# A two-graph GNN and mixture-of-experts kernel: another load order, the first norm applied behind the projection, and one set of masks written by TensorE

## The edit

It has these parts, and the lists of steps of all engines are written anew around them.

- The load of the first half of A's adjacency is issued ahead of the two loads of B's x. The small identity is no longer loaded but cast on the chip, and the loads of `later` (its first part) and `w0up` change places.
- In layer 0, TensorE turns x itself, not the normed x. The mean is taken out by weights multiplied once by the identity less 1/128 (`centre_near`, `centre_own`), and 1/std is multiplied on behind the projection, in the copies of `neighbours` and in `own`.
- Units 0 to 7 (the first half of A) have no `far`. The products start the bank, and then `take_out` adds one bfloat16 product, 128 by 256, of a mask matrix and the turned one-hot choice. The sign of these units isn't turned. Units 6 and 7 have one product of zeros more, on the other half of their bank.
- ScalarE's and VectorE's steps for this: `mask_weights`, `centering`, copies of the two centred weights, and the one-hot choice.

```diff
+        def sign_of(l, g, h):
+
+
+            return -1.0 if l == 1 and (g, h) != (A, 0) else 1.0
+
+        def spread_of(g, h):
+
+            return h if g == A else h + 1
+
...
             load_x(eng, A, 1)
+            load_adj(eng, A, 0)
             load_x(eng, B, 0)
             load_x(eng, B, 1)
-            load_adj(eng, A, 0)
             load_adj(eng, A, 1)
+            load(eng, later[:, 0:EARLY_N], later_d[:, 0:EARLY_N], early_in)
             load(eng, raw_0up[:, :], w0up_d, w0up_in)
-            load(eng, later[:, 0:EARLY_N], later_d[:, 0:EARLY_N], early_in)
-            load(eng, ident_b, consts_d[:, 0:P], choice_in)
...
             def turn(l, g, h):
 
                 need("ident_in", ident_in, 16)
                 if (l, g) == (2, A):
                     need("scores_ok", scores_ok, 1)
-                eng.wait_ge(xn_ok[g], l * HALVES + h + 1)
+                if l == 0:
+                    eng.wait_ge(x_in[h][g], 16)
+
+                else:
+                    eng.wait_ge(xn_ok[g], (l - 1) * HALVES + h + 1)
                 for t in range(HT):
-                    last = nc.tensor.transpose(spot(g, h)[:, t * P:(t + 1) * P], xn[g][:, h * HT + t, :],
-                                               col("ident"))
+                    last = nc.tensor.transpose(spot(g, h)[:, t * P:(t + 1) * P],
+                                               (xn if l else xs)[g][:, h * HT + t, :], col("ident"))
                 last.then_inc(xt_ps[g], 1)
 
+            def centre_near():
+
+                eng.wait_ge(centre_ok, 1)
+                mm(up[1][:, 0:D], centre[:, :], col("wg0", 0, D), start=False, stop=True, skip_group_check=True).then_inc(near_ps, 1)
+
+            def centre_own():
+                need("first_in", first_in, 16)
+                eng.wait_ge(centre_ok, 1)
+                mm(up[0][:, 0:D], centre[:, :], col("wg0", D, 2 * D), start=False, stop=True, skip_group_check=True).then_inc(own_ps, 1)
+
             def project0(g, h):
 
+                need("near_ok", near_ok, 1)
                 eng.wait_ge(xt_ok[g], h + 1)
                 for t in range(h * HT, (h + 1) * HT):
-                    last = mm(tiles[g][:, t, 0:D], xt[g][:, t * P:(t + 1) * P], col("wg0", 0, D), start=True, stop=True)
+                    last = mm(tiles[g][:, t, 0:D], xt[g][:, t * P:(t + 1) * P], wg0[:, 0:D], start=True, stop=True)
                 last.then_inc(y_ps[g], 1)
 
             def project_own(g):
 
-                need("first_in", first_in, 16)
+                need("own_ok", own_ok, 1)
                 need(f"xt_ok{g}", xt_ok[g], HALVES)
                 for t in range(NT):
-                    last = mm(tr[g][:, t * D:(t + 1) * D], xt[g][:, t * P:(t + 1) * P], col("wg0", D, 2 * D),
+                    last = mm(tr[g][:, t * D:(t + 1) * D], xt[g][:, t * P:(t + 1) * P], wg0[:, D:2 * D],
                               start=True, stop=True)
                 last.then_inc(z_ps[g], 1)
 
...
+            def turn_first_choice():
+                need("ident_b_ok", ident_b_ok, 1)
+                eng.wait_ge(first_choice, 1)
+                for t in range(HT):
+                    last = nc.tensor.transpose(spot(A, 0).bitcast(BF16)[:, t * P:(t + 1) * P], sel0_first[:, t, :],
+                                               ident_b)
+                last.then_inc(first_choice_ps, 1)
+
...
             def up_products(n):
                 kind, g, u, h = UNITS[n]
                 at = part_of(n)[0]
+                if FAR_FIRST <= n and kind == "K":
+                    need("far_ok", far_ok, n - FAR_FIRST + 1)
+                elif n >= 2:
+                    eng.wait_ge(hid_ok, n - 1)
                 if kind == "K":
-
-                    need("far_ok", far_ok, n + 1)
                     need(f"xt_lo{g}", xt_lo[g], h + 1)
                     need("w0up_ok", w0up_ok, u // CUT0_UNITS + 1)
                 else:
-                    eng.wait_ge(hid_ok, n - 1)
                     need(f"xt_lo{g}", xt_lo[g], 2 * HALVES)
                     need("w1up_ok", w1up_ok, u // CUT_UNITS + 1)
                 w = w0up if kind == "K" else w1up
-                three(up[n % 2][:, at], [w[:, u * P:(u + 1) * P] for w in w],
-                      [x[g][:, at] for x in (xt_h, xt_l)], kind == "F", True).then_inc(up_ps, 1)
+                last = three(up[n % 2][:, at], [w[:, u * P:(u + 1) * P] for w in w],
+                             [x[g][:, at] for x in (xt_h, xt_l)], kind == "F" or n < FAR_FIRST, n >= FAR_FIRST)
+                if n >= FAR_FIRST:
+                    last.then_inc(up_ps, 1)
+                elif n >= FAR_FIRST - 2:
+
+                    mm(up[n % 2][:, HALF[1]], warm[:, 0:P], warm[:, 0:HN], start=False, stop=True, skip_group_check=True)
+
+            def take_out(n):
+
+                u, at = UNITS[n][2], part_of(n)[0]
+                need("masks_ok", masks_ok, 1)
+                need("first_choice_ok", first_choice_ok, 1)
+                mm(up[n % 2][:, at], off_w[:, u, :], sel0_t[A][:, at], start=False, stop=True, skip_group_check=True
+                   ).then_inc(up_ps, 1)
 
...
             keep_warm(13)
             turn(0, A, 0)
+            centre_near()
             turn(0, A, 1)
+            centre_own()
             project0(A, 0)
             project0(A, 1)
             project_own(A)
             gather0(A, 0)
             turn(0, B, 0)
+            project0(B, 0)
             turn(0, B, 1)
-            project0(B, 0)
             gather0(A, 1)
+            project0(B, 1)
+            turn(1, A, 0)
             project_own(B)
-            turn(1, A, 0)
-            project0(B, 1)
             route0(A, 0)
             gather0(B, 0)
-            turn_choice0(A, 0)
             gather0(B, 1)
+            turn_first_choice()
+            turn(1, A, 1)
             up_products(0)
+            take_out(0)
             up_products(1)
-            turn(1, A, 1)
+            take_out(1)
+            route0(A, 1)
+            up_products(2)
+            take_out(2)
+            up_products(3)
+            take_out(3)
+            down0(0)
+            up_products(4)
+            take_out(4)
+            up_products(5)
             score_weights()
-            down0(0)
-            up_products(2)
+            turn_choice0(A, 1)
+            take_out(5)
+            up_products(6)
+            take_out(6)
             down0(1)
-            route0(A, 1)
-            up_products(3)
+            up_products(7)
             down0(2)
-            up_products(4)
+            take_out(7)
             down0(3)
-            up_products(5)
-            turn_choice0(A, 1)
+            up_products(8)
...
+            def centering():
+                need("ident_in", ident_in, 16)
+                act(centre[:, :], col("ident"), ACT.Copy, bias=-1.0 / D).then_inc(centre_ok, 1)
+
+            def near_weights():
+                eng.wait_ge(near_ps, 1)
+                act(wg0[:, 0:D], up[1][:, 0:D], ACT.Copy).then_inc(near_ok, 1)
+
...
             def neighbours(g, h):
                 eng.wait_ge(y_ps[g], h + 1)
-                at = slice(h * HT, (h + 1) * HT)
-                act(vals[g][:, at, 0:D], tiles[g][:, at, 0:D], ACT.Copy).then_inc(ysb_ok[g], 1)
+                eng.wait_ge(rstd_ok[g], h + 1)
+                for t in range(h * HT, (h + 1) * HT):
+                    last = act(vals[g][:, t, 0:D], tiles[g][:, t, 0:D], ACT.Copy, scale=rstd[g][:, t:t + 1])
+                last.then_inc(ysb_ok[g], 1)
+
+            def first_choice0():
+                eng.wait_ge(first_choice_ps, 1)
+                act(sel0_t[A][:, HALF[0]], spot(A, 0).bitcast(BF16)[:, 0:HN], ACT.Copy).then_inc(first_choice_ok, 1)
+
+            def mask_weights():
+
+                need("ident_in", ident_in, 16)
+                act(off_w[:, :, :].rearrange("p u (e j) -> p (u e) j", j=H0),
+                    col("ident", P - E0, P).unsqueeze(2).to_broadcast([P, E0, H0]), ACT.Copy, scale=-OFF
+                    ).then_inc(masks_ok, 1)
 
             def far(n):
 
                 _, g, u, h = UNITS[n]
-                need("warm_ps", warm_ps, 1)
                 need("numbers_ok", numbers_ok, 1)
-                need(f"who_rep_ok{g}", who_rep_ok[g], h + 1)
-                if n >= 2:
-                    need("hid_ok", hid_ok, n - 1)
+                need(f"who_rep_ok{g}", who_rep_ok[g], spread_of(g, h))
+                need("hid_ok", hid_ok, n - 1)
                 at = part_of(n)[0]
                 act(up[n % 2][:, at], who_rep[g][:, at], ACT.Abs, bias=minus_expert[:, u:u + 1], scale=FAR
...
+            mask_weights()
+            centering()
             whole(0, A, 0)
+            near_weights()
             whole(0, A, 1)
+            own_weights()
             neighbours(A, 0)
             neighbours(A, 1)
             whole(0, B, 0)
+            neighbours(B, 0)
             whole(0, B, 1)
-            neighbours(B, 0)
             up0_rounded(0)
             whole(1, A, 0)
             neighbours(B, 1)
```

(224 more changed lines are left out.)

86 lines of the change are left out of this document (42 added, 44 removed).

## What the kernel has to compute

```python
x = x + gnn0(layernorm(x), adj, weight, bias)  # relu([xn, (adj / rowsum) @ xn] @ weight + bias)
x = x + ffn0(layernorm(x), ...)                # top 1 of 32 experts: relu(relu(xn @ W1[e] + b1[e]) @ W2[e] + b2[e]), H = 32
x = x + gnn1(layernorm(x), adj, mask, ...)     # sigmoid attention over adj
x = x + ffn1(layernorm(x), ...)                # top 2 of 8 experts, gelu, H = 256
```

## Baseline

| | us |
|---|---|
| time, median of 3 runs | 124.04 (123.44 to 124.89) |
| the profiled execution: its time | 123.84 |
| the profiled execution: span of its slowest core | 122.1 (cores 120.5 to 122.1) |
| TensorE busy | 115.3 (94%) |
| VectorE busy | 81.2 (67%) |
| ScalarE busy | 73.6 (60%) |
| GpSimd busy | 19.8 (16%) |
| TensorE in the chain that ended last | 83% of the span |
| DMA in that chain | 7% of the span |

### Its profile

How to read it: one execution, slowest core, us unless ns; L and a number is a source line. 1 busy time by engine, 2 the same in 40 slices (tenths; PEclk the granted TensorE clock), 3 DMA queues, 4 the chain that set the end, 5 groups by cost and what they waited for, 6 DMA issues and landing times.

```text
span 122.1 us, 2466 instructions; the slowest of 8 cores (120.5 to 122.1 us)
## 1 busy us (share of the span) xinstructions
PE 115.3 (94%) x873; PEld 105.2 (86%) x873; DVE 81.2 (67%) x346; ACT 73.6 (60%) x149; POOL 19.8 (16%) x41
## 2 busy tenths in 40 slices
PE   5985999999999999999999999999999999999990
PEld 2355889999999989999989899989898899899990
DVE  0585597997882687798884876976499214173572
ACT  4031324699999999989784997437644645524000
POOL 5242020783040200024130000120030000000000
PEclk9999999999999999999999999999999999999999
DMA  2979999810000000000000000000000010100002
GB/s 67 194 186 318 318 368 341 311 67 0 5 0 3 0 0 5 0 0 3 0 5 0 0 0 0 5 0 0 0 3 3 5 43 0 43 0 0 5 0 86
DMA packets 4572, 7.28 MB, mean 60 GB/s; under 512 B 592, under 2 KB 3920, under 8 KB 4304
## 3 DMA queue, kind: packets, MB, share of 16 engines
q1 hardware_dynamic: 4272, 6.86, 18.3%
q10 hardware_dynamic: 288, 0.26, 0.8%
HBM read 6.60 MB, written 0.52 MB: 58 GB/s over the span
## 4 chain that ended last, share of the span: by engine, by line
PE 83%; DMA 7%; DVE 5%; SPq 1%; issue 1%; ACT 1%; DVEq 0%
PE wide_a L449 12%; PE up L334 10%; PE wide_b L449 10%; PE up L336 9%; PE up L335 9%; DMA adj_a<-in_adj 7%; PE wide_a L433 6%; PE wide_b L433 6%; PE wide_b L378 3%; PE wide_a L493 3%; PE wide_b L493 3%; DVE xs_b L1135 2%; PE wide_a L378 2%; SPq L227 1%; PE wide_a L476 1%
## 5 line engine op out<-in xcount | busy, mean ns | idle before, releaser
L765 ACT ACTIVATE hid<-up,later 128x256 f32<-128x256 f32 (+1 forms) x64 | 36.4, 576 | 17.5 <-PE up L336 17.4
L449 PEld LDWEIGHTS wide_a<-raw_dn,hid 128*128 128x128 f32 x128 | 15.7, 191 | 1.0 <-DVE xs_a L1135 0.2
L449 PE MATMUL wide_a<-raw_dn,hid 128*128 128x128 f32 x128 | 15.9, 275 | 0.0
L1135 DVE SCALAR_TENSOR_TENSOR xs_b<-wide_b,wsel_b,xs_b 128x128 f32<-128x128 f32 x30 | 8.5, 344 | 10.4 <-PE wide_b L449 10.3
L449 PEld LDWEIGHTS wide_b<-raw_dn,hid 128*128 128x128 f32 x120 | 14.3, 192 | 0.5
L449 PE MATMUL wide_b<-raw_dn,hid 128*128 128x128 f32 x120 | 14.4, 275 | 0.0
L280 POOL TENSOR_TENSOR rstd_a<-var_a,half 128x2 f32<-128x2 f32 x8 | 5.7, 711 | 37.3 <-DVE var_a L957 37.2
L1135 DVE SCALAR_TENSOR_TENSOR xs_a<-wide_a,wsel_a,xs_a 128x128 f32<-128x128 f32 x32 | 9.1, 344 | 3.2 <-PE wide_a L449 3.0
L433 PE MATMUL wide_a<-raw_0dn,hid 128*128 128x128 f32 x64 | 10.0, 279 | 0.0
L280 POOL TENSOR_TENSOR rstd_b<-var_b,half 128x2 f32<-128x2 f32 x8 | 5.8, 728 | 22.4 <-DVE var_b L957 22.4
L433 PE MATMUL wide_b<-raw_0dn,hid 128*128 128x128 f32 x64 | 8.8, 276 | 0.0
(11 more groups left out here) (230 smaller groups left out, 251.7 us busy)
## 6 DMA issues: line engine op xcount, KB each, us to landing
adj_a<-in_adj SPq DMA_DIRECT2D x2, 512.0 KB, 9.0
adj_b<-in_adj SPq DMA_DIRECT2D x2, 512.0 KB, 10.3
raw_up<-in_w1up SPq DMA_DIRECT2D x1, 1024.0 KB, 11.7
raw_dn<-in_w1dn SPq DMA_DIRECT2D x1, 1024.0 KB, 14.4
raw_0up<-in_w0up SPq DMA_DIRECT2D x1, 512.0 KB, 10.1
raw_0dn<-in_w0dn SPq DMA_DIRECT2D x1, 512.0 KB, 10.8
later<-in_later SPq DMA_DIRECT2D x1, 471.0 KB, 9.2
first<-in_first ACTq DMA_DIRECT2D x2, 128.0 KB, 3.8
```

The costliest lines, as they stand in the source:

```text
L449: return mm(summed_in(g, u // PER_E1, t), hid[:, n % HELD, at], raw_dn[:, u * D:(u + 1) * D], start=start, stop=stop, skip_group_check=True)
L765: act(hid[:, n % HELD, at], up[n % 2][:, at], func, bias=col(bias, u, u + 1), scale=sign).then_inc(hid_ok, 1)
L1135: last = v.scalar_tensor_tensor(xs[g][:, t], summed_in(g, e, t), wsel[g][:, t, e:e + 1], xs[g][:, t], ALU.mult, ALU.add)
```

## Timing with the edit

The kernel now needs 0.71% less time.

The changed kernel takes 123.34 us (median of 17 runs) against 124.18 us for the kernel before (17 runs). The ratio is 0.9929, with a 95% interval from 0.9904 to 0.9954. Repeated later on one chip, the two took 122.87 and 123.48 us, a ratio of 0.9954 (0.9934 to 0.9975). So the change is worth 0.6 to 0.9 us.

What follows compares the result with a forecast made beforehand. TensorE was taken to bound the kernel from its first gather on. Removed 1.2 + 0.4 + 0.3 + 0.3 us, added 1.1 + 0.1, about 1.0 us less: 123.1 us, between 121.4 and 124.8.

Steps and rivals of the forecast that it cites:

- TensorE bounds the kernel from its first gather on: After 1.33 us idle before the first gather, TensorE's products follow nearly without gaps, in the stage of the K units too.
- The adjacency lands 1.2 us earlier, and nearly all of it counts: Before the first gather: with 256 KB fewer ahead, A's adjacency lands 0.9 to 1.5 us earlier, taken as 1.2.
- Only some tenths come from taking the norm off the path: Ahead of the first gather: turning raw x gives only some tenths, as zero products hold TensorE until 6.7 us.
- The new order between the gathers closes 0.4 us: Between the gathers: the new order of steps may close another 0.4 us.
- Ten small products add 1.1 us where TensorE has no idle time: On TensorE: eight `take_out` and two zero products add 1.1 us, with no idle time to hide them.
- Without the eight distances ScalarE gives back only a few tenths: On ScalarE: eight `far` of 0.48 us each go; as TensorE is full there too, only a few tenths return.
- The way to a slower kernel: Each `take_out` costs 0.25 us more, second adjacency loads hold the gathers: 125.0 us; chance of slower 0.14.

## Looking back

### Why the prediction came out near the measured time, and which of its steps missed

The forecast was 1.0 us less, 123.1 us; 123.34 was measured, and 0.6 to 0.9 us less by the two comparisons. That the sum came close is in part luck: the gains of the load order and of the new step order were counted too high, and so was the cost of the mask products, and these errors cancelled.

**The main cause.** A's first adjacency half is loaded ahead of B's x, and the first norm, taken behind the projection, keeps TensorE and VectorE from paying for the late x. The first gather so starts at 9.67 to 9.97 us in the mean over the cores instead of 10.37, and what follows takes nearly as long as before (110.9 against 110.7 us). With the load order alone put back in the changed kernel, the runs with no lowered clock took 123.48 and 123.49 us against 123.41 before, and the ratio over its runs was 1.0036 where the changed kernel has 0.9954. With the load order alone moved in the kernel before, the time was 125.64, a ratio of 1.0186. With the norm and its order on VectorE put back in the changed kernel, it was 126.35, a ratio of 1.0218, and the cores with no lowered clock took 2.7 us longer than in the changed kernel. So neither part gained without the other. Whether the two alone would gain, without the mask products and the other new lists, was not run.

**"TensorE bounds the kernel from its first gather on": held.** In the first mixture unit 24 follows unit 0 by 27.86 us, before by 27.78, and the stretch from unit 24 to the end is 71.4 us, before 71.5. The new lists of the later stages gave nothing.

**"The adjacency lands 1.2 us earlier, and nearly all of it counts": the cause was right, the term mis-sized.** It was read from the profiled core, which waited 1.33 us. Of the other seven, five did not wait at all, since their gather's values were ready later than the adjacency. The mean start moved by 0.4 to 0.7 us and not 1.2. In the kernel before TensorE had waited 0.4 to 1.4 us for A's normed x on those five, so turning the raw x at once should help them to follow, but how much it did is not shown: with the norm put back and the early load kept, the mean start is 9.97 us; with the late load and the raw x it is 10.15; with both changes 9.67 and 9.97 in two executions. The early load alone in the kernel before gave 9.74, in an execution in which A's x landed 0.4 us earlier too. The Trainium skill says in "DMA: Bandwidth & Descriptors", section "Queues, rings and completion order", that each DMA engine takes the descriptors of a queue in their order in the ring. The traces agree: on the longest core VectorE can start on B's x, issued behind the adjacency, only at 10.84 us, when it lands, and started on it at 7.38 before.

**"Only some tenths come from taking the norm off the path": wrong, and the largest miss.** The forecast looked at TensorE ahead of the first gather, where the zero products hold it until 6.7 us, and there some tenths is about right (9.97 against 9.67 us). The norm's place matters behind that gather, for B. With B's x coming over 3 us later, TensorE waits for B's normed x (0.9 to 1.5 us on every core with the norm put back), and B's norms fall just where VectorE must take up A's gathered rows. With the norm ahead of the projection the stretch from the first gather to the first unit of the mixture took 13.96 us, with it behind 11.63.

**"The new order between the gathers closes 0.4 us": missed.** The stretch from the first gather to unit 0 took 11.61 to 11.63 us, before 11.48. It now holds two turns more (of A's second half, 0.22 us), so like for like the order gave about 0.1 us. On the two profiled cores TensorE's wait for the copy of B's turned x rose from 0.26 to 0.47 us, and its wait for A's next normed rows stayed (0.21 and 0.19 us).

**"Ten small products add 1.1 us where TensorE has no idle time": the price of one was right, 0.12 us; that nothing hides it was wrong.** Leaving the eight mask products out shortened the stretch from the first gather to the end by 0.47 us, not 1.0. "Ten" counts two zero products that stayed in, and whose cost was not measured.

**"Without the eight distances ScalarE gives back only a few tenths": about right.** From unit 0 to 24 the changed kernel took 0.08 us longer. It has those two turns fewer there (0.22 us less) and eight mask products more (0.52 us, by leaving them out); so 0.2 us came back, or up to 0.5 if the two zero products cost their full 0.12 us each. This is worked out from the traces and was not measured by itself. With the eight distances put back into the changed lists, the kernel took 125.83 us, and TensorE waited for them four times on one core, 1.1 us in all. But those lists were made for the mask products, and a step of VectorE set ahead of the first choice took part in that loss: the same stretch was 29.03 us there, and 27.78 in the kernel before, which has the same distances.

**The way to a slower kernel,** the mask products at 0.25 us apiece and the gathers held by the later loads, did not occur: 0.12 us, and the gathers moved with the first one.

### What to carry to other kernels

Moving a load ahead moves another one back, and the work that hangs on the later one lands at a new place in some engine's list; look at that engine before counting the gain. Here a reorder whose gain was 0.6 us or more together with a second change cost 1.8 to 2.3 us without it. A wait on the profiled core is the wait of one core: look at the same instruction on all of them before putting its length into a sum.

### What the runs showed of the hardware that was not expected

A wait at the start can cost more than its length. In the changed kernel with the load order put back, core 6 waited 2.21 us for the adjacency in the profiled run. These are its windows (busy time of TensorE, its weight loads, VectorE, ScalarE, GpSimd; granted clock; DMA share; GB/s):

```profile
8.00:10.80 2.80, 0.62 (x6) 0.43 (x4) 2.01 (x10) 0.46 (x2) 0.00 (x0) 1.00 0.98 287
10.80:14.20 3.40, 3.37 (x16) 3.40 (x17) 0.06 (x1) 0.00 (x0) 0.70 (x1) 0.54 0.97 298
14.20:16.00 1.80, 1.33 (x11) 1.06 (x10) 1.36 (x5) 0.44 (x2) 0.00 (x0) 0.93 1.05 341
16.00:20.00 4.00, 3.88 (x36) 3.69 (x35) 3.69 (x18) 2.41 (x8) 1.45 (x2) 1.00 1.02 358
```

TensorE was busy for 0.62 of the 2.8 us ahead of the gather. The granted clock fell from 1.00 to about half, the lower of the engine's two levels, just as the gather began, and the gather took 3.59 us where it takes 2.02 on core 4 of the changed kernel:

```profile
10.84 3.59 PE L408 MATMUL wide_a<-vals_a,adj_a 128*128 128x129 f32 x16 [2.21 <-DMA adj_a<-in_adj]
```

That core's span was 123.6 us, and those of the other seven 120.8 to 121.4. Core 1 of the same execution waited 1.47 us for its adjacency and kept a mean clock of 0.999. The Trainium skill says in "TensorE: Matmul & The Clock Gate", section "Part 1: The HAM clock gate": "the default state is throttled, and activity releases the throttle". The trace agrees: with TensorE at work again, the clock was back at 1.00 from 16 us on.

With the norm put back, TensorE waits for VectorE several times, and the same happened on two to four cores in each of four runs. These are the windows of its core 0:

```profile
12.00:14.00 2.00, 0.50 (x5) 0.31 (x5) 1.76 (x10) 0.00 (x0) 1.28 (x2) 1.00 1.05 342
14.00:16.00 2.00, 1.53 (x7) 1.29 (x8) 1.69 (x7) 0.38 (x1) 0.17 (x1) 0.70 0.99 310
16.00:18.00 2.00, 2.00 (x11) 2.00 (x10) 1.09 (x7) 1.29 (x3) 0.69 (x1) 0.50 1.01 316
```

TensorE was busy for 0.50 of 2 us, and then ran at half clock. In the kernel before and in the changed one such a core comes in fewer runs: one of the 17 runs before on the repeat's chip, 1 of 12 of the changed kernel's beside them and 4 of 17 of its first ones, had a single core at a mean clock below 0.99. Whether the change itself makes it more frequent is not shown; the median hides it.
